# Copying the down projection's bank before dividing the finished attention chunk, on VectorE

### What is the reference?

```python
xn = _layernorm(x, axis=-1)
att = einsum('bhql,bhkl->bhqk', q_for_k, k_lat) * L ** (-0.5)
att = softmax(where(causal, att, -inf), axis=-1)
y_lat = einsum('bhqk,bhkl->bhql', att, v_lat)
s = (y_lat @ l2o_w.T + l2o_b) ... @ cproj_w.T + cproj_b      # latent_attention(xn)
h = silu(xn @ wg.T) * (xn @ wu.T)                            # weights are integers / 127
g = silu(h @ wd.T)
return x + s * g
```

### What does the change do?

VectorE's work on a finished chunk is split in two: `read_y` (copy of the sums, products plus bias) and `divide_y` (reciprocal, product into `qT`). A pass over the plan collects the steps in which a down piece ends. In such a step `divide_y` is held until the down piece's copy has been issued; in all others it follows `read_y` at once, as before. The instructions and their number are the same; only VectorE's order differs.

```diff
-            def finish_y(idx):
+            def read_y(idx):
                 g, j = idx // NJ, idx % NJ
...
                 ve.scalar_tensor_tensor(Yc[:], Lc[:], bqk[:, 8 + g:9 + g], bank(1)[:, 0:256],
                                         ALU.mult, ALU.add).then_inc(y_v, 1)
+            def divide_y(idx):
+                g, j = idx // NJ, idx % NJ
                 ve.wait_ge(y_v, 4 * idx + 2)
                 ve.reciprocal(Lc[:], Lc[:]).then_inc(y_v, 1)
                 ve.wait_ge(y_v, 4 * idx + 3)
...
+            ends_down = set()
+            to_divide = []
+            step = None
+            for e in PLAN:
+                if e[0] == "X":
+                    step = e[1]
+                elif e[0] == "f" and ITEMS[e[1]][0] == "D" and e[3] == 24:
+                    ends_down.add(step)
...
                     elif it[0] == "D":
                         down_out(it[1], it[2])
                         to_gate = (it[1], it[2])
+                        for idx in to_divide:
+                            divide_y(idx)
+                        to_divide = []
...
                         if p == j:
-                            finish_y(NJ * g + j)
+                            read_y(NJ * g + j)
+                            if e[1] in ends_down:
+                                to_divide.append(NJ * g + j)
+                            else:
+                                divide_y(NJ * g + j)
...
                 elif e[0] == "E":
-                    finish_y(4 * NJ - 1)
+                    read_y(4 * NJ - 1)
+                    divide_y(4 * NJ - 1)
```

### Where does the old version spend its time?

One profiled execution on the slowest core, in us unless ns is written; L12 is line 12 of the kernel. 1 busy time (PEld: TensorE's weight loads), 2 busy tenths in 40 slices (PEclk: granted clock), 3 DMA queues, 4 the chain that ended last, 5 costly groups with the idle time before them and its releaser, 6 DMA issues.

```text
span 1039.0 us, 22042 instructions; the slowest of 8 cores (1032.3 to 1039.0 us)
## 1 busy us (share of the span) xinstructions
PE 915.7 (88%) x8238; PEld 398.4 (38%) x8364; DVE 633.2 (61%) x888; ACT 464.2 (45%) x621; POOL 96.6 (9%) x173
## 2 busy tenths in 40 slices
PE   1767999999999999999999889888888889989885
PEld 1333444444444444434334334333333334434331
DVE  5534465678988999899999642225322532253468
ACT  1434233222222222222222467666666669667670
POOL 1000110000000000000000111012010211010000
PEclk9988999999999999999999899999999995899999
DMA  9951642002221222121212101011010105107535
GB/s 217 235 119 22 90 75 40 1 1 32 31 33 29 33 30 38 24 39 24 41 22 41 21 2 32 2 32 24 10 32 1 32 1 93 22 2 202 175 103 173
DMA packets 36375, 56.59 MB, mean 54 GB/s; under 512 B 3248, under 2 KB 19632, under 8 KB 36272
## 3 DMA queue, kind: packets, MB, share of 16 engines
q0 software_dynamic: 15120, 27.62, 18.2%
q1 hardware_dynamic: 21152, 27.55, 8.7%
HBM read 74.39 MB, written 8.39 MB: 80 GB/s over the span
## 4 chain that ended last, share of the span: by engine, by line
PE 75%; DVE 9%; issue 7%; ACT 6%; POOL 1%; DMA 1%; DVEq 0%; ACTq 0%; SPq 0%; POOLq 0%
PE PS L561 74%; ACT pT L1082 4%; DVE Lc L920 2%; POOL pT L554 1%; DVE Dc L932 1%; DVE hbuf L965 1%; DMA hbuf<-x 1%; PE PS L621 1%; DVE Yc L917 1%; DVE hbuf L820 1%; DVE Lc L915 1%; DVE hbuf L821 1%; ACT L1109 0%; DVE mp L900 0%; ACT hbuf L1043 0%
## 5 line engine op out<-in xcount | busy, mean ns | idle before, releaser
L561 PE MATMUL PS<-xnT,ring 128*128 128x512 bf16 x1492 | 358.1, 386 | 22.8 <-ACT pT L1109 17.9
L900 DVE TENSOR_REDUCE mp<-PS 128x2 f32<-128x1024 f32 (+3 forms) x320 | 325.9, 1061 | 46.2 <-PE PS L561 43.7
L1082 ACT ACTIVATE pT<-PS 128x1024 bf16<-128x1024 f32 (+1 forms) x288 | 264.2, 971 | 86.8 <-PE PS L561 86.1
L561 PEld LDWEIGHTS PS<-xnT,ring 128*128 128x128 bf16 x1536 | 141.6, 99 | 195.5 <-issue 54.2
L561 PE MATMUL PS<-hbuf,ring 128*128 128x512 bf16 x710 | 180.5, 393 | 30.9 <-DVE Dc L932 22.4
L1109 ACT ACTIVATE pT<-PS 128x512 bf16<-128x512 f32 x96 | 57.3, 597 | 150.2 <-PE PS L561 150.1
L1112 ACT ACTIVATE pT<-PS 128x512 bf16<-128x512 f32 x96 | 57.3, 597 | 138.5 <-PE PS L561 135.2
L561 PEld LDWEIGHTS PS<-hbuf,ring 128*128 128x128 bf16 x768 | 67.7, 100 | 112.9 <-issue 52.9
L561 PE MATMUL PS<-qT,kT 32*128 32x256 bf16 (+2 forms) x1270 | 89.8, 292 | 15.5 <-DVE hbuf L965 8.4
L915 DVE COPY Lc<-PS 128x256 f32<-128x256 f32 x32 | 13.6, 423 | 116.7 <-PE PS L561 116.6
L932 DVE COPY Dc<-PS 128x512 f32<-128x512 f32 x32 | 22.0, 688 | 101.6 <-PE PS L561 101.4
(11 more groups left out here) (73 smaller groups left out, 587.5 us busy)
## 6 DMA issues: line engine op xcount, KB each, us to landing
hbuf<-xT SPq DMA_DIRECT2D x32, 256.0 KB, 5.8
out<-hbuf SPq DMA_DIRECT2D x32, 256.0 KB, 2.4
ring<-wg POOLq DMA_DIRECT2D x24, 256.0 KB, 4.3
ring<-wu POOLq DMA_DIRECT2D x24, 256.0 KB, 4.7
hbuf<-wqkv POOLq DMA_DIRECT2D x24, 256.0 KB, 4.3
ring<-wd POOLq DMA_DIRECT2D x24, 256.0 KB, 4.9
hbuf<-x SPq DMA_DIRECT2D x8, 512.0 KB, 11.6
vS<-x SPq DMA_DIRECT2D x8, 512.0 KB, 19.0
```

Of the source, the lines that this page charges most:

```text
L561: return pe.matmul(out, lhsT, rhs, start=start, stop=stop, skip_group_check=True)
L900: ve.tensor_reduce(mp_buf(t, g)[:, 2 * hp:2 * hp + 2, c], pr[:, :, 0:N], AX.X, ALU.max).then_inc(m_v, 1)
L1082: sc.activation(pT[n % 2][:, hp * 1024:(hp + 1) * 1024].rearrange("p (h q) -> p h q", h=2)[:, :, 0:N], PS[:, b * 512:(b + 2) * 512].rearrange(
```

### What were the times without the change?

| | |
|---|---|
| time, median of 3 runs | 1040.65 us (1040.43 to 1041.92) |
| time of the profiled execution | 1040.55 us |
| its span, slowest core (core 2) | 1039.0 us |
| spans of the 8 cores | 1032.3 to 1039.0 us |
| granted TensorE clock of the cores | 0.960 to 0.971 |
| busy, TensorE matmul / VectorE / ScalarE | 88% / 61% / 45% |
| chain that ended last: TensorE / VectorE / ScalarE | 75% / 9% / 6% |

### Faster or slower?

Run time went down by 2.2%.

The changed kernel took 1017.23 us (median of 4 runs, 1015.99 to 1018.40), the kernel before beside it 1040.54 us (1040.42 to 1041.92). The ratio is 0.9775, with a 95% interval of 0.9761 to 0.9790: 23.3 us faster. Four executions, of the kernel before and of two of the experiments, ran 7 to 13% longer with a lower granted clock on some cores, and they are left out of every time and ratio.

The account below looks back on a forecast made before the run. The prediction took TensorE, held up by VectorE's late copy, to bound the attention stage. It summed 11 x 1.6, about 17.6 us, taking 1040.65 to about 1023 us, between 1016 and 1033 us, with 0.89 for faster by over 0.2%.

Parts of the forecast that it names:

- What bounds the stage: Attention stage: TensorE sets the pace and is held up by VectorE, waiting 12 times, 22.4 us, for the copy into Dc.
- Both ways out of the copy: After the copy: the tanh and exponentials behind it move ahead too, as the chain leaves through them as often as through TensorE.
- The term that was mis-sized: Steps where chunk and piece finish together: three quarters of 2.20 us passed on, about 1.6 us, 11 times, about 17.6 us.
- two reasons given: Why only three quarters of 2.20 us pass: some pieces end late, and ScalarE may hold TensorE a little (10.1 us, 33 waits).
- capped the gain near 20 us: TensorE's waits for the copy into Dc, 22.4 us in all, were said to allow hardly more than 20 us.
- The way to the other side that was named: Denser TensorE gets a lower clock and product with tanh holds next copy: near 1044 us; slower by over 0.2% had 0.04.
- That the division is needed by nothing before the output projection: VectorE's division ends one copy, 0.69 us, later, harmlessly until the output projection, since bank 1 is free after the read.

### Why was the prediction right, and where its sizes were off?

The main cause of the measured 23.3 us: in the 11 steps in which a chunk and a down piece finish together, the copy of the down projection's bank stood 2.2 us behind the start of the division, and TensorE stood still until the copy had been made. With the copy first, TensorE's wait for it fell from 20.7 us to 0.3 us on core 1 (12 waits to 1), and the stage became 20.6 us shorter in just those 11 steps, on each of the eight cores. With the division put back in 4 of the 11 the kernel took 1027.2 us and in the other 7 it took 1027.0 us, so the gain is in these steps and in this order.

- **What bounds the stage.** That TensorE sets the pace and is held up by VectorE was right. Putting the tanh behind the exponentials, with the copy as late as before, took 28 us of waiting from ScalarE and left the time at 1039.6 us, against 1040.2 us before the change.
- **Both ways out of the copy.** That the tanh and the exponentials had to move along with the bank was right (in the 11 steps the chain before leaves the copy four times through the tanh and seven times through TensorE), and stronger than said: with the bank freed early but the tanh held until the division's end, the kernel took 1047.6 us, slower than before the change (the tanh starts 0.24 us later there than before, on average). Each path by itself is long enough to hold TensorE; moving one alone gained nothing.
- **The term that was mis-sized.** The forecast let three quarters of the 2.20 us pass, about 1.6 us in each of 11 steps, 17.6 us in all. Measured were 1.49 to 2.15 us, 1.88 us on average and 20.6 us in all. Of the two reasons given, the first is seen: some pieces end late, and in 10 of the 11 steps the copy now waits 0.15 to 0.81 us for TensorE. The second, that ScalarE may hold TensorE, is not: what the copy gained reached the next copy undiminished in those 10 steps.
- **The term that was missing.** Behind four of the waits the granted clock had fallen to one half for about 3.4 us each, which cost another 5.6 us on core 1 (about 2.8 us on cores 5 and 6, where it fell behind two). The forecast capped the gain near 20 us by the sum of the waits. A wait of TensorE costs more than its length when the matmuls behind it run at 1.2 GHz: eight of them took 3.36 us behind a wait of 1.84 us, and 1.90 us without it.
- **What was luck.** On core 7, the slowest after the change, the terms that the forecast did not have cancel: 5.6 us for the clock behind the waits, less 3.0 us for a later start of the stage and 2.6 us for longer stretches at half clock towards the end. Its span fell by 20.4 us; on core 1 it fell by 29.8 us.
- **The way to the other side that was named** was a denser TensorE that is granted a lower clock, and a product with the tanh that holds the next copy. For the clock it went the other way: between 600 and 830 us core 1 of the kernel before has 13.6 us at half clock (twice the shortfall of the granted clock, summed over windows of 5 us), and the changed kernel none in the same work. The Trainium skill, "Perfetto Trace Analysis", section "Matmul Optimizations", says that the engine scales its power with its utilization, so that matmuls should be issued back to back; this trace agrees at four of the 11 waits, with a granted clock of 0.66 over 5 us behind one of them and 1.00 without the wait, and not at the other seven, behind which it stayed full. The product with the tanh held no copy: 26 of the 32 copies waited for TensorE, and directly ahead of the other six stands work on a chunk.
- **That the division is needed by nothing before the output projection** was right with one exception. Where two chunks end in steps next to each other (108 and 109), the division now stands ahead of the next chunk's read, which lost the 2.38 us that the copy had gained, and TensorE's longest wait for `Yc` rose from 0.3 to 0.7 us; 1.7 us of that step's gain were left behind it.
- **Not foreseen: the spread over the cores.** Spans were 1032 to 1039 us before and 1006 to 1017 us after, and the slowest core counts. Late in the stage all cores run a long stretch at half clock. On core 7 the half-clock time after 830 us was 43 us before and 50 us after, on core 1 it went from 44 to 24 us; the first lost 2.6 us of its gain there, and the second gained more. Why it is longer on one core than on another is not shown.

### What carries over to other kernels?

In an engine that works through its list in order, put first what frees a bank or a buffer and what another engine waits for, and last what nothing needs soon: look for pairs in the chain of waits where a long instruction whose result is needed late (here a reciprocal of 1.75 us) stands right ahead of a short one that TensorE needs. Before crediting one waiter, follow every path that leaves the late instruction, since relieving one of two gained nothing here (1039.6 and 1047.6 us, against 1040.2 us before and 1017.2 us with both). Count a wait of TensorE at its length and look at the granted clock behind it too.

### What did the runs show of the hardware that was not expected?

The fall of the clock is tied neither to one wait nor to its length. One step (64) of the kernel before, in one execution, TensorE on core 1:

```profile
787.32 2.84 PE L561 MATMUL PS<-hbuf,ring 128*128 128x512 bf16 x8 [1.84 <-DVE Dc L932]
```

And on core 5:

```profile
788.91 1.89 PE L561 MATMUL PS<-hbuf,ring 128*128 128x512 bf16 x8 [1.84 <-DVE Dc L932]
```

After the same wait of 1.84 us the same eight matmuls took 2.84 us on the one core and 1.89 us on the other, whose granted clock stayed at 1.00. Between two kernels it is the same: nine matmuls, after waits of 2.16 and 2.17 us, took 2.10 us with the division put back in 4 of the 11 steps and 3.71 us in the kernel before. Of the 11 waits of the kernel before, 1.5 to 2.2 us long, four had a fall behind them on six cores and two on the other two cores. The other seven had none there on any core; but with the tanh put behind the exponentials and the copy as late as before, one of these seven (step 39) had a fall behind it on all eight cores. The two levels themselves are plain: eight matmuls of 512 columns took 1.90 us at full clock and 3.36 us mostly at half. The Trainium skill, "TensorE: Matmul & The Clock Gate", section "What's actually happening", describes a gate that goes by how busy the engine has been lately, with 1.2 and 2.4 GHz as its levels; that the granted clock is either one half or full agrees with these levels, and what decides at a given wait is left open by the runs here.
